# Graph network, third layer: log-softmax as ScalarE copies from undivided rows; first layer: values scaled by ScalarE

## The diff under test

In the third layer the rows stay undivided. The maximum is taken of the undivided rows, and its product with the reciprocal of the sum, negated, is the bias of the exponentials, which get the reciprocal as a scale per partition. The log-softmax is then eight ScalarE copies with scale and bias, and VectorE only adds the residual to them. The shift (`lower`) stands ahead of `spread`. The reciprocal has two buffers. In the first layer the values that are stored are made by the ScalarE function that the second and third layers use, in place of one VectorE multiply.

```diff
@@ ScalarE
 def relu(g):
-    after(act, y_made, g - 1)
-    after(act, exps_done, g - 1)
+    after(act, neg_made, g - 1)
+    after(act, lsm_made, g - 1)
     nc.scalar.activation(t1[:, :, :], acc[:, g % 3, :, :], ACT.Relu).then_inc(relu_done.sem, 1)
 def softmax_sums(g):
+    b = g % 2
     after(act, neg_made, g)
+    after(act, x1_made, g - 1)
     for c in range(C):
-        ins = nc.scalar.activation(t1[:, c, :], t2[:, c, :], ACT.Exp, bias=sm[:, 5, c:c + 1], accum_out=sm[:, 6, c:c + 1])
+        ins = nc.scalar.activation(t2[:, c, :], t1[:, c, :], ACT.Exp, bias=sm[:, 5, c:c + 1], scale=sinv[:, b, c:c + 1],
+                                   accum_out=sm[:, 6, c:c + 1])
...
+def log_softmax(g):
+    b = g % 2
+    after(act, shift_made, g)
+    for c in range(C):
+        ins = nc.scalar.activation(t2[:, c, :], t1[:, c, :], ACT.Identity, bias=shift[:, c:c + 1], scale=sinv[:, b, c:c + 1])
+    ins.then_inc(lsm_made.sem, 1)
...
-if 0 < l < 3 and lo <= g - back < hi:
+if l < 3 and lo <= g - back < hi:
     values(g - back)
...
+if l == 2 and lo <= g - 1 < hi:
+    log_softmax(g - 1)
 if l < 3 and lo <= g < hi:
     relu(g)
@@ VectorE
 def row_masks(g):
-        if g < L1:
-            after(dve, rmask_done, g)
-            landed(dve, rows_out, g - 2)
-            tt(yout[:, g % 2, :, :], RS[:, 0:C, :], wide(rmask[:, :]), ALU.mult).then_inc(value_ready.sem, 1)
-def normalised(g):
+def largest(g):
     after(dve, relu_done, g)
     after(dve, sinv_done, g)
-    tt(t2[:, :, :], t1[:, :, :], wide(sinv[:, 0:C]), ALU.mult).then_inc(y_made.sem, 1)
-    after(dve, y_made, g)
-    rmax(sm[:, 4, :], t2[:, :, :], AX.X).then_inc(c_link, 1); max_made = mark()
+    rmax(sm[:, 4, :], t1[:, :, :], AX.X).then_inc(c_link, 1); max_made = mark()
     need(max_made)
-    tsc(sm[:, 5, :], sm[:, 4, :], -1.0, None, ALU.mult).then_inc(neg_made.sem, 1)
+    stt(sm[:, 5, :], sm[:, 4, :], -1.0, sinv[:, g % 2, 0:C], ALU.mult, ALU.mult).then_inc(neg_made.sem, 1)
+def lower(g):
+    after(dve, ln_ready, g)
+    after(dve, lsm_made, g - 1)
+    tt(shift[:, :], sm[:, 5, :], sm[:, 7, :], ALU.subtract).then_inc(shift_made.sem, 1)
 def residual(g):
-    after(dve, ln_ready, g)
-    tt(shift[:, :], sm[:, 4, :], sm[:, 7, :], ALU.add).then_inc(shift_made.sem, 1)
-    after(dve, shift_made, g)
-    tt(RS[:, C:2 * C, :], t2[:, :, :], wide(shift[:, :]), ALU.subtract).then_inc(c_link, 1); lsm_made = mark()
-    need(lsm_made)
+    after(dve, lsm_made, g)
     after(dve, value_ready, g - 1)
-    tt(RS[:, 0:C, :], RS[:, C:2 * C, :], x0[:, j:j + C, :], ALU.add).then_inc(x1_made.sem, 1)
+    tt(RS[:, 0:C, :], t2[:, :, :], x0[:, j:j + C, :], ALU.add).then_inc(x1_made.sem, 1)
...
+if l == 2 and lo <= g - 1 < hi:
+    lower(g - 1)
 if l > 0 and lo <= g + 2 < hi:
     spread(g + 2)
 if l == 2 and lo <= g - 1 < hi:
     residual(g - 1)
```

More of the change, by code:

```diff
@@ L245, in gnn_kernel @@
         sden = sb("sden", [P, NH * C])
-        sinv = sb("sinv", [P, NH * C])
+        sinv = sb("sinv", [P, 2, NH * C])
         lnv = sb("lnv", [P, C])
@@ L310, in gnn_kernel @@
             signal(s, 1, L3) for s in ("t1_made", "ag_turned", "agT_ready", "wo_ready", "t3_made", "cen_made"))
-        y_made, neg_made, exps_done, ln_ready, shift_made, x1_made = (
-            signal(s, 1, L2) for s in ("y_made", "neg_made", "exps_done", "ln_ready", "shift_made", "x1_made"))
+        neg_made, exps_done, ln_ready, shift_made, lsm_made, x1_made = (
+            signal(s, 1, L2) for s in ("neg_made", "exps_done", "ln_ready", "shift_made", "lsm_made", "x1_made"))
         acc_out, rows_out, out_done = landing("acc_out", 3), landing("rows_out", 2), landing("out_done", 2, 16 * C, L3)
@@ L1344, in sums @@
                     if l == 2:
-                        after(dve, y_made, g - 1)
-                        nc.vector.reciprocal(heads(sinv[:, :], l), sums_of(g)).then_inc(sinv_done.sem, 1)
+                        after(dve, lsm_made, g - 2)
+                        nc.vector.reciprocal(heads(sinv[:, b, :], l), sums_of(g)).then_inc(sinv_done.sem, 1)
                     if l == 3:
@@ L1349, in sums @@
                         need(sden_done)
-                        nc.vector.reciprocal(heads(sinv[:, :], l), heads(sden[:, :], l)).then_inc(sinv_done.sem, 1)
+                        nc.vector.reciprocal(heads(sinv[:, b, :], l), heads(sden[:, :], l)).then_inc(sinv_done.sem, 1)
                         after(dve, sinv_done, g)
@@ L1353, in sums @@
                         after(dve, ag_turned, g - 1)
-                        w = heads(sinv[:, :], l).rearrange("p h c -> p c h").unsqueeze(3).broadcast_to([P, C, H, F])
+                        w = heads(sinv[:, b, :], l).rearrange("p h c -> p c h").unsqueeze(3).broadcast_to([P, C, H, F])
                         tt(t1[:, :, :].rearrange("p c (h f) -> p c h f", h=H), t.rearrange("p c (h f) -> p c h f", h=H),
@@ L1442, in _ @@
                         if l == 2 and lo <= g - 1 < hi:
-                            normalised(g - 1)
+                            largest(g - 1)
                         if lo <= g - back < hi:
```

## What the kernel has to compute

```python
# layers 1 to 3
kj = k[src] + e
alpha = jnp.sum(q[dst] * kj, axis=-1) / jnp.sqrt(jnp.float32(D))
p = jnp.exp(alpha - amax[dst]); w = p / denom[dst]
agg = jax.ops.segment_sum((v[src] + e) * w[:, None], dst, num_segments=N)
x = jax.nn.relu(agg + x @ Ws + bs)
if i < L - 1: x = _layer_norm(x, ln_gamma[i], ln_beta[i])
...
return jax.nn.log_softmax(x, axis=1)          # after the third
...
x = _layernorm(x + _L0_gnn_ref(...), axis=-1)
x = _layernorm(x + _L1_gnn_ref(...), axis=-1)
```

## The kernel as it stood

| what | value |
|---|---|
| median of 3 runs | 3498.35 us (3494.84 to 3518.4) |
| the profiled execution | 3493.34 us, span 3491.4 us |
| busy share of the span | VectorE 81%, GpSimd 66%, TensorE 61%, ScalarE 47% |
| 520 to 1150 us (first layer) | VectorE 567.28, ScalarE 424.38 of 630 us, TensorE clock 0.84 |
| 1800 to 2419 us (third layer) | VectorE 572.83, ScalarE 408.67 of 619 us, TensorE clock 0.79 |

### Profiler output for the unedited kernel

One profiled execution on the slowest core, in us unless ns is written; L12 is line 12 of the kernel. 1 busy time (PEld: TensorE's weight loads), 2 busy tenths in 40 slices (PEclk: granted clock), 3 DMA queues, 4 the chain that ended last, 5 costly groups with the idle time before them and its releaser, 6 DMA issues. The chain is left out here.

```text
span 3491.4 us, 44851 instructions
## 1 busy us (share of the span) xinstructions
PE 2120.5 (61%) x11023; PEld 1607.1 (46%) x11023; DVE 2834.2 (81%) x8912; ACT 1653.6 (47%) x5452; POOL 2295.5 (66%) x2371
## 2 busy tenths in 40 slices
PE   6746876777777377777656666663544444444442
PEld 1125665666666266666445555553333333333331
DVE  8966796999999778888869999998676776777675
ACT  0015776666666378888736666665111111111111
POOL 7777777665565177777367556550777777777774
PEclk7768897888888688888867788776666666666665
DMA  3149855555555255665433333331211111111110
GB/s 62 26 106 279 242 173 146 141 144 145 146 138 141 84 159 174 181 177 172 148 81 102 106 102 96 105 102 43 57 48 45 48 49 45 45 48 49 46 40 21
DMA packets 413495, 372.10 MB, mean 107 GB/s; under 512 B 259419, under 2 KB 265807, under 8 KB 413237
## 3 DMA queue, kind: packets, MB, share of 16 engines
q1 hardware_dynamic: 335501, 295.73, 28.1%
q0 software_dynamic: 75520, 73.10, 10.8%
q10 hardware_dynamic: 2216, 0.42, 0.1%
HBM read 206.51 MB, written 167.29 MB: 107 GB/s over the span
## 5 line engine op out<-in xcount | busy, mean ns | idle before, releaser
L551 POOL DMA_INDIRECT T<-rows,rowL x784 | 747.8, 954 | 246.3 <-issue 236.8
L551 POOL DMA_INDIRECT T<-x_and_rows,src_i x392 | 379.9, 969 | 226.3 <-issue 116.4
L551 POOL DMA_INDIRECT T<-rows,rowF x392 | 374.5, 955 | 228.4 <-PE psT L693 116.6
L551 POOL DMA_INDIRECT x<-in_x,dst_i x392 | 393.0, 1003 | 136.2 <-issue 131.9
L554 POOL DMA_INDIRECT out<-yout,out_i x392 | 390.4, 996 | 127.6 <-issue 118.5
L739 PE MATMUL psKV<-wkv,fT 128*128 128x128 f32 x2352 | 394.6, 318 | 0.0
L739 PEld LDWEIGHTS psKV<-wkv,fT 128*128 128x128 f32 x2352 | 333.6, 219 | 84.5 <-issue 84.5
L1302 DVE SCALAR_TENSOR_TENSOR XS<-XS,cont,V 128x64 f32<-128x64 f32 x1173 | 334.9, 286 | 38.6
L1336 DVE SCALAR_TENSOR_TENSOR acc<-acc,ex,prod 128x64 f32<-128x64 f32 x1173 | 334.2, 285 | 37.3 <-issue 0.3
L712 PE MATMUL psX<-ident,XS 128*128 128x128 f32 x588 | 134.0, 372 | 323.7 <-DVE XS L1302 323.7
L724 PE MATMUL psQ<-wq,xT 128*128 128x128 f32 x1568 | 323.9, 372 | 7.1 <-ACT xT L919 7.1
(11 more groups left out here) (308 smaller groups left out, 5657.5 us busy)
## 6 DMA issues: line engine op xcount, KB each, us to landing
acc_rows<-acc SPq DMA_DIRECT2D x196, 256.0 KB, 2.4
rows<-yout SPq DMA_DIRECT2D x147, 256.0 KB
V<-rows SPq DMA_DIRECT2D x147, 256.0 KB, 3.3
rows<-nval SPq DMA_DIRECT2D x96, 256.0 KB, 2.9
S<-rows SPq DMA_DIRECT2D x96, 256.0 KB, 3.9
T<-in_edge_attr SPq DMA_DIRECT2D x81, 256.0 KB
T<-in_edge_attr SPq DMA_DIRECT2D x66, 224.0 KB
T<-rows,rowL POOLq DMA_INDIRECT x784
```

Source lines behind the costliest of these rows:

```text
L551: nc.gpsimd.indirect_dma_start(tile, None, table, bass.IndirectOffsetOnAxis(index, 0)).then_inc(semaphore, 16)
```

## On the chip

Change in run time: +1.0%.

The changed kernel takes 3535.17 us (median of 9 runs, 3526.99 to 3552.54) against 3496.81 us before (9 runs): 1.0105 times the time, 95% interval 1.0083 to 1.0127.

A forecast was written before the change was run, and what follows sets the result against it. The prediction took one loop between ScalarE and VectorE to bound the third layer's step, and ScalarE as nearly the limit in the first. 3498 + 60 - 20 = 3538 us; it said 3536, range 3506 to 3556.

The forecast's parts named there:

- The price of the operand: Third layer, ScalarE: eight copies with scale and bias need 2.7 us; the exponentials' second operand adds 0.75 us a step.
- The loop: Third layer: statistics, exponentials, logarithm, residual, scores, statistics set the step, though VectorE is busy almost without a gap.
- 1.2 for such a step: Third layer: add 1.2 us later, exponentials 0.75 us more, division with handover 0.72 us less; 1.2 us more per step.
- 60 us more: Third layer: 1.2 us more per step over 49 steps.
- If the second operand cost nothing: Strongest way to be faster: third layer's step falls 0.25 us, 12 us in all, to 3466 us; faster by over 1%: 0.07.
- 0.72 had been counted for the division: Third layer: taking the division by the sums off VectorE saves 0.69 us, with its handover 0.72, per step.
- The step of the prediction that failed: First layer: ScalarE becomes nearly the limit, so 0.4 us of 0.61 a step is gained, 20 us less.

## Looking back

### Why the prediction was right

- **Main cause.** The changed kernel is 38 us slower, 3535.17 us against 3496.81, because its third layer loses 66 us and its first layer gains 31.5. The loss is the price of a second per-partition operand. In each of the third layer's 49 steps sixteen ScalarE instructions, eight exponentials and eight log-softmax copies, carry both a scale and a bias and take 425 ns each, where an instruction with one such operand takes 332. All of them lie on the loop that sets the step. With the bias left out of the copies alone the changed kernel took 3501.26 us, with the scale left out of the exponentials too 3465.10 us: 70 us less, and by the step (14.38 to 13.69 to 12.96 us) 49 x 1.42 = 70 us. With one operand each, the copies just break even with the VectorE passes that they replace: 12.96 us a step against 13.02 before.
- **The price of the operand.** The prediction read it from a place the change does not touch: six copies with scale and bias in the second layer's trace, 0.33 us apart, where copies with only a scale stood 0.24 us apart. Carried over to Exp it held: the exponentials started 0.33 us apart before and 0.42 us after, 0.73 us for eight. The Trainium skill (ScalarE: Activation LUTs, section "What ACT_TABLE_LOAD costs") says that each operand of one value per partition adds about 93 ns to an ACTIVATE; the trace agrees, with 425 - 332 = 93 ns.
- **The loop.** The prediction followed one loop: scores, statistics with the logarithm of the variance, exponentials and their logarithm, residual add, scores again. In one step of each trace, from the logarithm of the sums to the residual add it was 3.62 us before and 4.86 after; from the logarithm of the variance to that of the sums 3.23 and 3.96; from the scores to the logarithm of the variance 5.59 and 4.90. The differences are +1.24 (the add waits for the copies), +0.73 (the exponentials) and -0.69 (the division is gone), together 1.28 us; the prediction had 1.2 for such a step, and the mean over the layer is 1.36. VectorE lost two passes of 0.69 us a step, and its time went into waiting: in that step 1.89 us for the copies and 0.84 us ahead of the shift, which by the code waits for the logarithm of the sums. Before, a long column-by-column pass lay over that logarithm; now it comes behind the shift. These 2.73 us of waiting are, to 0.01 us, the 1.38 us of passes saved and the 1.36 us by which the step grew.
- **The third layer was mis-sized a little.** Forecast were 60 us more; the stretch from its first ReLU to the kernel's end became 66.3 us longer. If the second operand cost nothing, the step was to fall by 0.25 us; with the second operands taken out it fell by 0.06 (13.02 to 12.96). In one step of that run the residual add came 0.49 us later behind the logarithm of the sums than before (4.11 us against 3.62), and the stretch from the scores to the logarithm of the variance was 0.54 us shorter (5.05 against 5.59), where 0.72 had been counted for the division. So moving the log-softmax to ScalarE is worth nearly nothing here even without its dearer instructions: VectorE's saved time turns into waiting for the copies (58.1 us over some 46 steps of that run).
- **The first layer was mis-sized more.** The step of the prediction that failed is that ScalarE, nearly the limit, would give back a third of the 0.61 us a step that VectorE saves, so that 20 us are left. The layer got 31.5 us shorter, 0.64 us a step, so all of it was kept; this part alone made the kernel 3467.43 us against 3498.98. ScalarE had waited 79.9 us for the running sums and 34.4 us for the node pass's rows; the copies went into these waits, of which 4.4 and 6.6 us are left. Single steps did run long: one lasted 12.99 us between ReLUs (871.75 to 884.74), as long as those before. But the next lasted 11.59 (to 896.33), VectorE's sums began 12.45 us apart in that stretch (880.84 to 893.29), and the mean between the layer's 49 ReLUs is 12.29 us (587.4 to 1177.3), against 12.92 before (564.7 to 1185.1). That the buffers between the engines let a step make up for the one before it is argued from this, not tested.
- **Sum, and what was luck.** +66 and -31.5 against the forecast's +60 and -20, and 1.9 us from the second layer: 37 us, where the medians show 38 and the prediction's sum had 40. The two misses had opposite signs, so the total was closer than its terms. The forecast of 3536 us was 2 us under its own sum of 3538, for no stated reason; that it lies within 1 us of the result is luck. The choice between "within 1%" and "slower by over 1%", given 0.41 and 0.52, was not decided: the ratio is 1.0105, and its interval (1.0083 to 1.0127) has the line inside it.

### What to carry to other kernels

Before arithmetic is folded into the scale or bias of a ScalarE instruction, price the instruction with all its per-partition operands. On the short rows here (64 elements) the second one cost more than a quarter of it, 93 of 332 ns, and eight times that per step where it is called per column. Work moved off a busy engine paid here where the receiving engine was waiting at that point (the first layer: of 114 us of ScalarE's waits 11 are left, and 31.5 us were gained). It did not pay where the giver must then wait for the receiver in the same step (the third layer: 1.38 us of passes saved, the step 1.36 us longer, and with the cheaper instructions still only 0.06 shorter). Read the loop of waits that closes a step, not the busy shares: VectorE was busy for 572.83 of 619 us in the third layer, and relieving it made the layer longer.

### What the runs showed that was not expected

The part ahead of the first layer, which none of these edits touches, is not of one length: the first layer's first ReLU started at 564.7 us in the kernel before, at 572.6, 573.4 and 573.1 in three of the experiments, but at 587.4 in the profile of the change and 590.3 in that with the third layer's part alone. That is up to 26 us, as much as an effect looked for here. The traces show where it arises: GpSimd fetches rows of the input with 392 indirect transfers, the last of which started between 530.0 and 535.9 us in the four shorter ones and at 558.0 and 561.1 us in the two longer. VectorE then stood still for them at the start of the first layer, 53.6 us in the profile of the change:

```profile
L1270 DVE MEMSET M<- 128x1 f32 x1 | 0.1, 59 | 53.6 <-DMA x<-in_x,dst_i 53.6
```

In the kernel before this wait was 2.9 us. Why the transfers take longer in some executions was not tried, and the other executions have no trace to show theirs. A single execution's total would mislead by that much, where the starts of a stage's own instructions do not.

In the changed first layer a step of 12.99 us, longer than the mean of 12.29, was followed by one of 11.59, so an engine's longest step is no bound on the layer's rate here.
